# Expert 0 of a mixture layer from the raw input, and the experts' second bias on VectorE

## The chip, the cores and the metric

The kernel runs on the 8 NeuronCores of one Trainium2 chip, each core with one of the 8 images of the batch (256 tokens of 96 channels) and the same weights. There is no traffic between cores. The metric is device microseconds of the slowest core, the median over runs.

## The reference, cut to what matters

Four layers follow one another: a spectral one with its MLP, a convolutional one with its MLP, an attention with a binarised MLP, and an attention with a mixture of four experts. The change touches the last one:

```python
t = t + attention(_ln_t(t))                       # second attention, bias b_proj
x = _ln_t(t)                                      # (t - mean) / sqrt(var + 1e-5), no gain, no bias
probs  = softmax(x @ gate_w + gate_b)             # 4 experts
mask   = one_hot(top_k(probs, 2)).sum()
masked = probs * mask / (sum(probs * mask) + 1e-9)
h = gelu(einsum('bsd,edh->ebsh', x, w1) + b1, approximate=False)   # 96 -> 384, all four experts
y = einsum('ebsh,ehd->ebsd', h, w2) + b2                           # 384 -> 96
t = t + einsum('bse,ebsd->bsd', masked, y)
```

## The kernel before

Each core holds its 256 tokens as two halves of 128 (t = 0, 1), token on partition, channel on the free axis (X). There is no loop over tiles beyond that: the program is written out, one queue per engine (TensorE "pe", ScalarE "act", VectorE "dve", GpSimd "pool", SyncE for the loads), and counting semaphores order the queues. Each queue runs strictly in the order in which it is written. All weights come in a few packs at the start; the last pack is "l3". All data is fp32, so that each product is two passes, two instructions in the trace.

A norm goes like this. VectorE takes statistics (bn_stats L936, bn_aggr L939), GpSimd raises the variance to -0.5 (rstd, L1318), VectorE subtracts and multiplies (normed, L947). TensorE turns both halves (L350) into two banks, ScalarE copies half 0 (L786) and VectorE half 1 (L960) to normed_t, channel on partition. While the norm is on its way, TensorE runs filler products on a tile of zeros (keep_warm, L340).

The two attentions avoid this wait. They turn X itself (L560), and queries and keys come from centred weights: the matrix "centre" (identity minus 1/96) times the weights (L383), copied back by ScalarE (L795), takes the mean out. The scale rstd is turned and spread over the partitions (L568), copied by ScalarE (r_wide, L872), and multiplied in by VectorE (L1152). ScalarE loads the table of Exp ahead of each attention and that of Gelu behind it, each time with an idle activation (L790).

In the mixture layer (norm MO) all four experts and the gate start from normed_t. TensorE makes the gate product (L721) and expert 0's first product by halves (L724), then for each expert e the first product of e + 1 (L735, three tiles of 128 hidden units) and the second product of e (L744). ScalarE applies Gelu with the first bias (L921). The first products use three banks in turn, so each waits for the Gelu of three tiles before. VectorE computes the gates in twelve steps (L1272 to L1295) with one power on GpSimd between them, and adds each expert's output times its gate to X (L1302). The second bias is a product too: TensorE turns the gates (L751), ScalarE copies them, TensorE multiplies them with b2 (L758), and VectorE adds the result to X (L1308) behind expert 2.

Ahead of the second attention, at the end of the binarised MLP, TensorE spreads a maximum (L681) and runs five fillers; VectorE makes the new X (L1253), from which that attention starts.

Of the kernel before, what the change touches and what calls it, by code (L numbers as in the profile page):

```python
# [17 lines left out]
ALU = mybir.AluOpType  # L18
ACT = mybir.ActivationFunctionType
# [3 lines left out]
HH, WW, C = 16, 16, 96  # L23
P = 128
TOK = HH * WW
HALVES = TOK // P
HID = 4 * C
HT = HID // P
# [28 lines left out]
UP_FIRST, UP_REST = (0, 1), (2,)  # L57
# [27 lines left out]
UP_XS, UP_L0, UP_CONV, UP_L1, UP_A2, UP_F2, UP_A3 = range(1, 8)  # L85
# [13 lines left out]
           "b_out": C, "n2_g": 1, "n2_b": 1, "w1": HID, "b1": HT, "w2": HT * C, "b2": C},  # L99
    "l2": {"w_qkv": QKV_W, "w_proj": C, "qw1": HID, "qw2": HT * C, "qb1": HT, "qb2": C, "top": 1, "low": 1},  # L100
    "l3": {"w_qkv": QKV_W, "w_proj": C, "b_proj": C, "gate_w": NE, "gate_b": NE, "rank": 2 * NE * NE,
           "e_b1": NE * HT, "e_b2": C, "e_w1": NE * HID, "e_w2": NE * HT * C},
}
WROWS = C + NB
TAP_ROWS = 9
# [13 lines left out]
def build_program(nc):  # L119
# [6 lines left out]
    with ctx:  # L126
        def sb(name, shape, dt=F32):
            return ctx.enter_context(nc.sbuf_tensor(name, shape, dt))

        def sem(name):  # L130
            return ctx.enter_context(nc.semaphore(name))

        psum = ctx.enter_context(nc.psum_tensor("psum", [P, 8, 512], F32))


        X = sb("X", [P, HALVES, C])
        pack = {n: sb(f"pack_{n}_sb", [PACK_ROWS[n], spots(w)[1]]) for n, w in PACKS.items()}
# [20 lines left out]
        e_w1 = part("l3", "e_w1", C).rearrange("p (e h) -> p e h", e=NE)  # L158
# [5 lines left out]
        ident = ident_sb[:, :]  # L164
# [21 lines left out]
        mixed_t = sb("mixed_t", [C, 2, TOK])  # L186
        scaled_out, column_sums = sb("scaled_out", [C, 2, C]), sb("column_sums", [P, 2, C])
        x_biased, shift, x_mixed = (sb(n, [P, HALVES, C]) for n in ("x_biased", "shift", "x_mixed"))
        hidden = sb("hidden", [P, NE, HT, TOK])
        raw_t, qk_t, r_wide = sb("raw_t", [C, TOK]), sb("qk_t", [P, 2, 2, TOK]), sb("r_wide", [P, TOK])  # L190
        nmax = sb("nmax", [P, HALVES, NH])
# [13 lines left out]
        gates, gates_t = sb("gates", [P, HALVES, NE]), sb("gates_t", [NE, TOK])  # L205
        warm = sb("warm", [P, WARM], BF16)
        idle = sb("idle", [P, 2])

# [52 lines left out]
        gates_t_filled, gates_turned, gate_bias_filled = sem("gates_t_filled"), sem("gates_turned"), sem("gate_bias_filled")  # L261
        eup_filled, ehidden_ready, edown_filled = sem("eup_filled"), sem("ehidden_ready"), sem("edown_filled")
        e_added = sem("e_added")

        half = lambda t, n=P: slice(P * t, P * t + n)

# [67 lines left out]
        def _(pe):  # L334
            mm = nc.tensor.matmul

            def keep_warm(n, bank):

                for _ in range(n):
                    mm(psum[0:WARM, bank, :], warm[:, :], warm[:, :].unsqueeze(1).broadcast_to([P, 512 // WARM, WARM]), start=True, stop=True)  # L340
# [377 lines left out]
            def gate_or_up(k, t):  # L718

                if k < 0:  # L720
                    signalled(mm(psum[:, GATE_BANK, NE * t:NE * t + NE], normed_t[:, half(t)], part("l3", "gate_w", C),  # L721
                                 start=True, stop=True), t, gate_filled)
                else:
                    signalled(mm(psum[:, k, half(t)], e_w1[:, 0, half(k)], normed_t[:, half(t)], start=True, stop=True),  # L724
                              t, eup_filled)

            by_halves(MO, (-1, *UP_FIRST), gate_or_up, UP_REST)

            def expert_up(e):
                for k in range(HT):  # L730
                    n = HT * e + k
                    if n >= EUP_BANKS:

                        pe.wait_ge(ehidden_ready, n - EUP_BANKS + 1)
                    mm(psum[:, n % EUP_BANKS, 0:TOK], e_w1[:, e, half(k)], normed_t[:, :], start=True, stop=True  # L735
                       ).then_inc(eup_filled, 1)

            def expert_down(e):
# [9 lines left out]
            def turn_gates():  # L748
                pe.wait_ge(gate_step, GATE_STEPS)
                for t in range(HALVES):  # L750
                    ins = nc.tensor.transpose(psum[0:NE, GATE_BANK, half(t)], gates[:, t, :], ident)  # L751
                ins.then_inc(gates_t_filled, 1)

            def gate_bias():

                pe.wait_ge(gates_turned, 1)
                for t in range(HALVES):
                    ins = mm(psum[:, GATE_BANK, C * t:C * t + C], gates_t[:, half(t)], part("l3", "e_b2", NE),  # L758
                             start=True, stop=True)
                ins.then_inc(gate_bias_filled, 1)  # L760

            for e in range(NE):
                if e + 1 < NE:
                    expert_up(e + 1)
                if e == 1:
                    turn_gates()
                expert_down(e)
                if e == 2:
                    gate_bias()

        @block_ctx.scalar
        def _(act):
# [140 lines left out]
                nc.scalar.activation(qh[:, k, cols], qy1[:, k, cols], ACT.Gelu, scale=qscale[:, 0:1]).then_inc(qh_ready, 1)  # L913

            act.wait_ge(pack_loaded["l3"], 16)
            attention_act(1, A3)
            turned_half(MO)
            for n in range(NE * HT):
                e, k = divmod(n, HT)
                act.wait_ge(eup_filled, n + 1)  # L920
                nc.scalar.activation(hidden[:, e, k, :], psum[:, n % EUP_BANKS, 0:TOK], ACT.Gelu,  # L921
                                     bias=e_b1[:, e, k:k + 1]).then_inc(ehidden_ready, 1)
                if n == 2 * HT:
                    act.wait_ge(gates_t_filled, 1)
                    nc.scalar.activation(gates_t[:, :], psum[0:NE, GATE_BANK, 0:TOK], ACT.Copy).then_inc(gates_turned, 1)

        @block_ctx.vector
        def _(dve):
# [365 lines left out]
            gate(nc.vector.reciprocal(gate1[:, :], gate1[:, :]))  # L1294
            gate(nc.vector.tensor_tensor(gates[:, :, :], gates[:, :, :], spread_e, ALU.mult))  # L1295
            assert steps[0] == GATE_STEPS
            for e in range(NE):
                for t in range(HALVES):
                    dve.wait_ge(edown_filled, HALVES * e + t + 1)
                    if e:  # L1300
                        dve.wait_ge(e_added, HALVES * (e - 1) + t + 1)
# [3 lines left out]
                if e == 2:  # L1305
                    dve.wait_ge(gate_bias_filled, 1)
                    dve.wait_ge(e_added, HALVES * (e + 1))
                    nc.vector.tensor_tensor(X[:, :, :], psum[:, GATE_BANK, 0:HALVES * C].rearrange("p (t c) -> p t c", t=HALVES),  # L1308
                                            X[:, :, :], ALU.add).then_inc(x_updated, 1)
                    dve.wait_ge(x_updated, HALVES * UP_A3 + 1)  # L1310

        @block_ctx.gpsimd
        def _(pool):
# [187 lines left out]
```

## Time and profile before

| | |
|---|---|
| median of 3 runs | 98.07 us (97.9 to 98.49) |
| profiled execution | 97.95 us, span of core 5 96.2 us (other cores 95.3 to 96.1) |
| TensorE busy | 86.0 us (89%), 610 instructions |
| VectorE busy | 58.7 us (61%), 202 instructions |
| ScalarE busy | 42.7 us (44%), 129 instructions |
| GpSimd busy | 25.4 us (26%), 56 instructions |
| DMA | 6.32 MB |

The span runs from the first to the last instruction of a core, and the time of an execution is some 1.75 us longer. A matmul's row holds its way through the array too, so that rows in a stream overlap, and the busy share of TensorE is an upper limit of its use. Fillers count as busy. The mixture layer takes about the last 15 us, the second attention the 13 us ahead of it.

### The profile page before, as it was taken

The numbers are of one execution on the slowest core, as the hardware profiler recorded it, in microseconds if no ns is written. First come the engines' busy times: TensorE is split into PE (matmuls) and PEld (weight loads), VectorE is DVE, ScalarE is ACT, GpSimd is POOL, SyncE is SP. The second block draws the span as 40 slices with busy tenths as digits, with TensorE's granted clock in tenths as the row PEclk, the third lists the DMA queues.
The fourth block names the chain that finished last, engine by engine and source line by source line (L and its number), as shares of the span: only waits on it lengthen the run. The fifth ranks groups of instructions, "written<-read, shape, count | busy, mean of one in ns | idle before, by whom it ended". The sixth has DMA issues, their size and how long they took to land.

```text
span 96.2 us, 1731 instructions; the slowest of 8 cores (95.3 to 96.2 us)
## 1 busy us (share of the span) xinstructions
PE 86.0 (89%) x610; PEld 60.6 (63%) x610; DVE 58.7 (61%) x202; ACT 42.7 (44%) x129; POOL 25.4 (26%) x56
## 2 busy tenths in 40 slices
PE   5969999999999998999789889799878988999990
PEld 2348465678479883975565557364546644999980
DVE  3428893585774577554998466839389837651241
ACT  4324363015620034581797830571269862556500
POOL 7412899250730134040002040002400204330000
PEclk9999999999999999999999999999999999999998
DMA  1989999984000000000000000000000000000001
GB/s 42 112 266 243 252 357 397 356 332 187 0 3 0 0 7 0 0 0 0 3 0 7 0 0 0 0 0 0 3 3 7 0 0 0 0 0 0 7 0 41
DMA packets 2052, 6.32 MB, mean 66 GB/s; under 512 B 490, under 2 KB 755, under 8 KB 1915
## 3 DMA queue, kind: packets, MB, share of 16 engines
q1 hardware_dynamic: 2025, 6.20, 21.7%
q8 instruction: 5, 0.08, 0.4%
q14 instruction: 4, 0.03, 0.1%
q10 hardware_dynamic: 18, 0.01, 0.0%
HBM read 6.10 MB, written 0.10 MB: 64 GB/s over the span
## 4 chain that ended last, share of the span: by engine, by line
PE 59%; DVE 14%; ACT 12%; DMA 5%; POOL 3%; issue 3%; SPq 0%; POOLq 0%; DVEq 0%
ACT probs L895 10%; PE psum L744 6%; DMA pack_dft_sb<-pack_dft 5%; PE psum L735 4%; PE psum L511 4%; PE psum L340 3%; PE psum L390 3%; POOL rstd L1318 3%; PE psum L630 3%; PE psum L398 3%; DVE normed L947 3%; PE psum L409 2%; PE psum L350 2%; PE psum L419 2%; PE psum L429 2%
## 5 line engine op out<-in xcount | busy, mean ns | idle before, releaser
L1318 POOL TENSOR_TENSOR rstd<-moments,exponent 128x1 f32<-128x1 f32 x18 | 9.9, 559 | 34.6 <-DVE moments L939 14.7
L340 PE MATMUL psum<-warm 128*64 128x512 bf16 x43 | 14.1, 452 | 1.0 <-POOL warm L1329 1.0
L895 ACT ACTIVATE probs<-psum,nmax 128x128 f32<-128x128 f32 (+1 forms) x24 | 9.7, 427 | 4.2 <-DVE nmax L1170 4.2
L340 PEld LDWEIGHTS psum<-warm 128*64 128x64 bf16 x43 | 4.6, 126 | 7.1 <-issue 4.1
L1170 DVE TENSOR_REDUCE nmax<-psum 128x1 f32<-128x128 f32 (+1 forms) x24 | 6.7, 349 | 1.6 <-PE psum L597 1.6
L790 ACT ACT_TABLE_LOAD x5 | 6.4, 1283 | 1.5 <-PEq L1496 1.4
L921 ACT ACTIVATE hidden<-psum,pack_l_sb 128x256 f32<-128x256 f32 x12 | 5.2, 470 | 3.5 <-PE psum L735 2.0
L621 PE MATMUL psum<-ident,probs 128*128 128x128 f32 x36 | 5.9, 288 | 0.7 <-ACT probs L895 0.5
L744 PE MATMUL psum<-pack_l_sb,hidden 128*128 128x96 f32 x48 | 6.0, 275 | 0.0
L744 PEld LDWEIGHTS psum<-pack_l_sb,hidden 128*128 128x128 f32 x48 | 5.8, 192 | 0.2
L1387 POOL COPY rec_wide<-rec 128x64 f32<-128x64 f32 (+1 forms) x6 | 1.4, 254 | 16.4 <-DVE rec L1183 16.4
L1353 POOL TENSOR_TENSOR by_im<-pack_w_sb,spectrum_im 96x576 f32<-96x576 f32 (+1 forms) x4 | 5.0, 1258 | 2.8 <-ACT spectrum_im L818 2.5
L597 PE MATMUL psum<-qk_t 32*128 32x128 f32 (+1 forms) x48 | 4.3, 365 | 1.6 <-DVE qk_t L1163 1.3
L1302 DVE SCALAR_TENSOR_TENSOR X<-psum,gates,X 128x96 f32<-128x96 f32 x8 | 2.4, 317 | 5.1 <-PE psum L744 5.0
L621 PEld LDWEIGHTS psum<-ident,probs 128*128 128x128 f32 x36 | 3.8, 141 | 2.7 <-ACT probs L895 1.9
L1177 DVE COPY probs_t<-psum 128x384 f32<-128x384 f32 x10 | 5.1, 541 | 0.6 <-PE psum L621 0.6
L895 ACT ACTIVATION_READ_ACCUMULATOR probs<-psum,nmax 128x1 f32 x24 | 5.1, 212 | 0.0
L735 PE MATMUL psum<-normed_t,pack_l_sb 96*128 96x256 f32 x18 | 4.5, 388 | 0.0
L1012 DVE TENSOR_TENSOR by_re<-pack_w_sb,psum 104x576 f32<-104x576 f32 (+1 forms) x5 | 4.2, 868 | 0.4 <-DMA pack_w_sb<-pack_w 0.4
L350 PE MATMUL psum<-ident,normed 128*96 128x128 f32 x10 | 3.1, 309 | 1.5 <-DVE normed L947 1.4
L597 PEld LDWEIGHTS psum<-qk_t 32*128 32x128 f32 x48 | 2.3, 183 | 3.0 <-DVE qk_t L1163 2.1
L511 PE MATMUL psum<-tap_w,pieces 97*128 97x192 f32 x24 | 4.2, 330 | 0.0
(207 smaller groups left out, 178.7 us busy)
## 6 DMA issues: line engine op xcount, KB each, us to landing
pack_l_sb<-pack_l SPq DMA_DIRECT2D x1, 1754.0 KB, 17.2
pack_l_sb<-pack_l SPq DMA_DIRECT2D x1, 837.5 KB, 11.1
pack_w_sb<-pack_w SPq DMA_DIRECT2D x3, 234.0 KB
pack_l_sb<-pack_l SPq DMA_DIRECT2D x1, 674.5 KB, 13.2
pack_w_sb<-pack_w SPq DMA_DIRECT2D x1, 468.0 KB
pack_l_sb<-pack_l SPq DMA_DIRECT2D x1, 385.0 KB, 9.4
pack_m_sb<-pack_m SPq DMA_DIRECT2D x1, 337.5 KB, 9.5
pack_dft_sb<-pack_dft SPq DMA_DIRECT2D x1, 295.0 KB, 4.9
```

Of the source, the lines that this page charges most:

```text
L340: mm(psum[0:WARM, bank, :], warm[:, :], warm[:, :].unsqueeze(1).broadcast_to([P, 512 // WARM, WARM]), start=True, stop=True)
L511: ins = mm(psum[:, PIECE_BANKS[k], 0:INNER], pieces[:, k, dy:dy + HH, :].rearrange("p y x -> p (y x)"), tap_w[:, k, dy, :], start=(dy == 0 ...
L597: ins = mm(psum[:, SCORE_BANKS[h], cols], qk_t[rows, u, 0, half(part_of)], qk_t[rows, u, 1, moving], start=False, stop=(part_of > 0))
L621: ins = nc.tensor.transpose(psum[:, PROBS_TURN[h], half(n)], probs[:, h, half(n)], ident)
L735: mm(psum[:, n % EUP_BANKS, 0:TOK], e_w1[:, e, half(k)], normed_t[:, :], start=True, stop=True).then_inc(eup_filled, 1)
L744: ins = mm(psum[:, edown_bank(e, t), 0:C], hidden[:, e, k, half(t)], e_w2[:, e, k, :], start=(k == 0), stop=(k == HT - 1))
L790: nc.scalar.activation(idle[:, 1:2], idle[:, 0:1], f)
L895: ins = nc.scalar.activation(probs[:, h, cols], psum[:, SCORE_BANKS[h], cols], ACT.Exp, bias=nmax[:, t, h:h + 1], accum_out=prob_sums[:, t ...
L921: nc.scalar.activation(hidden[:, e, k, :], psum[:, n % EUP_BANKS, 0:TOK], ACT.Gelu, bias=e_b1[:, e, k:k + 1]).then_inc(ehidden_ready, 1)
L1170: ins = nc.vector.tensor_reduce(nmax[:, t, h:h + 1], psum[:, SCORE_BANKS[h], cols], AX.X, ALU.max, negate=True)
L1177: nc.vector.tensor_copy(probs_t[:, h, :], psum[:, PROBS_TURN[h], 0:BLOCKS]).then_inc(probs_dve, 1)
L1318: nc.gpsimd.tensor_tensor(rstd[:, l, t:t + 1], moments[:, l, t, 1:2], exponent[:, t:t + 1], ALU.pow).then_inc(rstd_ready, 1)
```

## The change

Expert 0's first product takes raw X (e_raw) and centred weights (w_first) instead of normed_t, so that it needs neither the mean nor rstd. Its weights are centred by a product ahead of the second attention, in the place of two fillers, and copied by ScalarE ahead of Exp's table load. X is now written from PSUM by ScalarE, not VectorE. TensorE turns X and rstd beside normed, makes expert 0's first product by halves between these transposes, and only then the gate product. VectorE multiplies the three tiles of expert 0 by the spread rstd (e_r) into SBUF (e_scaled), and Gelu reads that. Expert 1's first product takes one bank that is free and two that the multiplies free. The gate transposes, the ScalarE copy and the bias product are gone: b2 is loaded on all partitions (288 more columns in pack "l3"), and VectorE adds gate times b2 for each expert and half, those of experts 0 and 1 behind the adds of expert 0, expert 2's behind expert 1, expert 3's behind expert 2.

```diff
+BIASES_BEHIND = {0: (0, 1), 1: (2,), 2: (3,)}
-           "e_b1": NE * HT, "e_b2": C, ...
+           "e_b1": NE * HT, "e_b2": NE * C, ...
+        FIRST_BANK, FIRST_UP, ER_BANKS = 0, (0, 1, 4), (6, 7)
+        eup_bank = lambda n: FIRST_UP[n] if n < HT else (2, 0, 1)[n % EUP_BANKS]
 # TensorE, ahead of the second attention
-            keep_warm(5, 4)
+            mm(psum[0:C, FIRST_BANK, 0:HID], part("l1", "centre", C), e_w1[:, 0, :], start=True, stop=True).then_inc(first_filled, 1)
+            keep_warm(3, 4)
+            pe.wait_ge(first_centred, 1)
             attention(1, A3)
-            turn(MO)
-            (gate_or_up, by_halves over normed_t)
+            turn_raw_mo(0)
+            keep_warm(1, 0)
+            turn_raw_mo(1)
+            spread_mo(0)
+            pe.wait_ge(eraw_copied, 1)
+            first_up(0, 0)
+            first_up(1, 0)
+            pe.wait_ge(normed_ready, normed_no(MO, 0))
+            first_up(2, 0)
+            turn_mo(0)
+            spread_mo(1)
+            pe.wait_ge(eraw_copied, 2)
+            for k in range(HT):
+                first_up(k, 1)
+            turn_mo(1)
+            pe.wait_ge(er_copied, 2)
+            for t in range(HALVES):
+                turned(t, MO)
+                ins = mm(psum[:, GATE_BANK, ...], normed_t[:, half(t)], part("l3", "gate_w", C), ...)
+            ins.then_inc(gate_filled, 1)
             def expert_up(e):
-                    if n >= EUP_BANKS:
+                    if n >= 2 * HT:
                         pe.wait_ge(ehidden_ready, n - EUP_BANKS + 1)
+                    elif n > HT:
+                        pe.wait_ge(e_scaled_ready, n - HT)
-                if e == 1:
-                    turn_gates()
                 expert_down(e)
-                if e == 2:
-                    gate_bias()
 # ScalarE
+            act.wait_ge(first_filled, 1)
+            nc.scalar.activation(w_first[:, :], psum[0:C, FIRST_BANK, 0:HID], ACT.Copy).then_inc(first_centred, 1)
             attention_act(1, A3)
-            turned_half(MO)
+            for t in range(HALVES):
+                act.wait_ge(stats_ready, HALVES * MO + t + 1)
+                nc.scalar.activation(X[:, t, :], psum[:, PROJ_BANK + t, 0:C], ACT.Copy).then_inc(x_updated, 1)
+            (e_raw of half 0 and 1, e_r of half 0, normed_t of half 0, e_r of half 1: a copy each)
 # VectorE
-            norm_update(MO, PROJ_BANK, proj_filled, 1)
-            turned_half(MO)
+            (statistics of both halves, normed of both halves, the copy of normed_t of half 1)
+            dve.wait_ge(er_copied, HALVES)
+            for k in range(HT):
+                dve.wait_ge(eup_filled, k + 1)
+                nc.vector.tensor_tensor(e_scaled[:, k, :], psum[:, FIRST_UP[k], 0:TOK], e_r[:, :], ALU.mult
+                                        ).then_inc(e_scaled_ready, 1)
 # VectorE, behind the two adds of expert e
+                for b in BIASES_BEHIND.get(e, ()):
+                    for t in range(HALVES):
+                        dve.wait_ge(e_added, HALVES * e + t + 1)
+                        if b != BIASES_BEHIND[e][0]:
+                            dve.wait_ge(e_bias_added, HALVES * (b - 1) + t + 1)
+                        nc.vector.scalar_tensor_tensor(X[:, t, :], e_b2[:, b, :], gates[:, t, b:b + 1], X[:, t, :],
+                                                       ALU.mult, ALU.add).then_inc(e_bias_added, 1)
```

## Rows read from the trace of the kernel before

**Rows 1.** The list of cores: span and mean granted TensorE clock.
```profile
core 5: 96.2 us, clock 0.997
```
**Rows 2.** The page's 40 equal slices: granted TensorE clock and DMA, in tenths.
```profile
PEclk9999999999999999999999999999999999999998
...
DMA  1989999984000000000000000000000000000001
```
**Rows 3.** The chain that ended last, from 79 us: start, us, what.
```profile
83.54 1.46 PE psum L735 x6
84.99 1.31 PE psum L744 x12
86.31 1.32 PE psum L735 x6
87.63 0.22 PE psum L751 x2
...
91.80 0.61 PE psum L758 x4
92.41 1.52 PE psum L744 x12
...
93.96 0.32 DVE X L1302
```
**Rows 4.** The timeline, 78 to 87 us: start, us, instruction, idle before and releaser.
```profile
79.22 0.27 DVE L936 BATCH_NORM_STATS2 stats<-psum 128x6 f32<-128x96 f32 x1 [0.36 <-PE psum L675]
...
79.47 0.20 ACT L790 ACTIVATE idle<-idle 128x1 f32<-128x1 f32 x1
...
79.79 1.07 POOL L1318 TENSOR_TENSOR rstd<-moments,exponent 128x1 f32<-128x1 f32 x2 [2.98 <-DVE moments L939]
...
81.68 0.29 DVE L960 COPY normed_t<-psum 96x128 f32<-96x128 f32 x1 [0.41 <-PE psum L350]
...
82.40 1.14 PE L724 MATMUL psum<-normed_t,pack_l_sb 96*128 96x128 f32 x8
82.58 0.17 DVE L1272 TENSOR_TENSOR score<-psum,pack_l_sb 128x8 f32<-128x8 f32 x1 [0.61 <-PE psum L721]
...
82.91 2.60 ACT L921 ACTIVATE hidden<-psum,pack_l_sb 128x256 f32<-128x256 f32 x6 [1.47 <-PE psum L724]
...
83.43 1.56 PE L735 MATMUL psum<-normed_t,pack_l_sb 96*128 96x256 f32 x6
...
86.14 0.54 DVE L1302 SCALAR_TENSOR_TENSOR X<-psum,gates,X 128x96 f32<-128x96 f32 x2
```
**Rows 5.** The timeline, 62 to 70 us.
```profile
62.88 1.28 ACT L790 ACT_TABLE_LOAD   x1
...
64.08 0.32 PE L681 MATMUL psum<-ident,qmax 128*128 128x128 f32 x1
...
66.38 0.27 ACT L869 ACTIVATE raw_t<-psum 96x128 f32<-96x128 f32 x1 [2.01 <-PE psum L560]
...
67.91 0.32 PE L568 MATMUL psum<-ident,rstd 128*128 128x128 f32 x1 [0.26 <-POOL rstd L1318]
...
68.78 0.42 DVE L1152 TENSOR_TENSOR qk_t<-psum,r_wide 128x256 f32<-128x256 f32 x1 [0.37 <-PE psum L575]
```
**Rows 6.** Three lines' instructions: duration ns min/median/max, first and last start us, forms.
```profile
L1253 DVE SCALAR_TENSOR_TENSOR X<-qy,pack_l_sb,X x2: 277/298/319, 65.7 to 66.4; 128x96 f32<-128x96 f32 x2
...
L383 PE MATMUL psum<-pack_l_sb x4: 564/567/568, 23.7 to 36.1; 96*96 96x480 f32 x4
...
L795 ACT ACTIVATE pack_l_sb<-psum x2: 567/567/567, 24.7 to 36.8; 96x480 f32<-96x480 f32 x2
```
**Rows 7.** ScalarE's timeline in the first attention.
```profile
40.80 1.28 ACT L790 ACT_TABLE_LOAD   x1
...
42.37 0.27 ACT L869 ACTIVATE raw_t<-psum 96x128 f32<-96x128 f32 x1
```
**Rows 8.** Core 6, window: us, busy PE, PEld, DVE, ACT, POOL, PEclk, DMA share, GB/s.
```profile
94.00:95.30 1.30, 0.00 (x0) 0.00 (x0) 0.00 (x0) 0.00 (x0) 0.00 (x0) 0.54 0.14 38
```

More of the change, by code:

```diff
@@ L188, in build_program @@
         x_biased, shift, x_mixed = (sb(n, [P, HALVES, C]) for n in ("x_biased", "shift", "x_mixed"))
+        w_first, e_raw, e_r = sb("w_first", [C, HID]), sb("e_raw", [C, TOK]), sb("e_r", [P, TOK])
+        e_scaled = sb("e_scaled", [P, HT, TOK])
         hidden = sb("hidden", [P, NE, HT, TOK])
@@ L204, in build_program @@
         cmp_a, cmp_b = sb("cmp_a", [P, HALVES, NE * NE]), sb("cmp_b", [P, HALVES, NE * NE])
-        gates, gates_t = sb("gates", [P, HALVES, NE]), sb("gates_t", [NE, TOK])
+        gates = sb("gates", [P, HALVES, NE])
         warm = sb("warm", [P, WARM], BF16)
@@ L260, in build_program @@
         gate_filled, gate_step, gate_exp_ready = sem("gate_filled"), sem("gate_step"), sem("gate_exp_ready")
-        gates_t_filled, gates_turned, gate_bias_filled = sem("gates_t_filled"), sem("gates_turned"), sem("gate_bias_filled")
         eup_filled, ehidden_ready, edown_filled = sem("eup_filled"), sem("ehidden_ready"), sem("edown_filled")
-        e_added = sem("e_added")
+        e_added, e_bias_added = sem("e_added"), sem("e_bias_added")
+        first_filled, first_centred, eraw_filled, eraw_copied, er_filled, er_copied, e_scaled_ready = (sem(n) for n in (
+            "first_filled", "first_centred", "eraw_filled", "eraw_copied", "er_filled", "er_copied", "e_scaled_ready"))
         half = lambda t, n=P: slice(P * t, P * t + n)
@@ L710, in _ @@
             spread(1, QSPREAD_BANKS[1])
-            keep_warm(5, 4)
+            mm(psum[0:C, FIRST_BANK, 0:HID], part("l1", "centre", C), e_w1[:, 0, :], start=True, stop=True).then_inc(first_filled, 1)
+            keep_warm(3, 4)
+            pe.wait_ge(first_centred, 1)
             attention(1, A3)
-            turn(MO)
[L718 to L725, printed above, removed]
@@ L727, in _, with turn_raw_mo, turn_mo @@
-            by_halves(MO, (-1, *UP_FIRST), gate_or_up, UP_REST)
+            def turn_raw_mo(t):
+                pe.wait_ge(x_updated, HALVES * (UP_A3 - 1) + t + 1)
+                nc.tensor.transpose(psum[0:C, turn_banks[MO][t], half(0)], X[:, t, :], ident).then_inc(eraw_filled, 1)
+            def turn_mo(t):
+                pe.wait_ge(normed_ready, normed_no(MO, t))
+                nc.tensor.transpose(psum[0:C, turn_banks[MO][t], half(1)], normed[:, t, :], ident).then_inc(turn_filled, 1)
@@ new lines, in spread_mo, with first_up @@
+            def spread_mo(t):
+                pe.wait_ge(rstd_ready, HALVES * MO + t + 1)
+                nc.tensor.transpose(psum[:, ER_BANKS[t], 0:P], rstd[:, MO, t:t + 1].broadcast_to([P, P]), ident
+                                    ).then_inc(er_filled, 1)
+            def first_up(k, t):
+                signalled(mm(psum[:, FIRST_UP[k], half(t)], w_first[:, half(k)], e_raw[:, half(t)], start=True, stop=True),
+                          t, eup_filled)
+            turn_raw_mo(0)
+            keep_warm(1, 0)
@@ new lines, in _ @@
+            turn_raw_mo(1)
[14 more added lines that the diff above has]
+                turned(t, MO)
+                ins = mm(psum[:, GATE_BANK, NE * t:NE * t + NE], normed_t[:, half(t)], part("l3", "gate_w", C),
+                         start=True, stop=True)
@@ L731, in expert_up @@
                     n = HT * e + k
-                    if n >= EUP_BANKS:
+                    if n >= 2 * HT:
                         pe.wait_ge(ehidden_ready, n - EUP_BANKS + 1)
-                    mm(psum[:, n % EUP_BANKS, 0:TOK], e_w1[:, e, half(k)], normed_t[:, :], start=True, stop=True
+                    elif n > HT:
+                        pe.wait_ge(e_scaled_ready, n - HT)
+                    mm(psum[:, eup_bank(n), 0:TOK], e_w1[:, e, half(k)], normed_t[:, :], start=True, stop=True
                        ).then_inc(eup_filled, 1)
@@ L746, in expert_down @@
                     ins.then_inc(edown_filled, 1)
[L748 to L760, printed above, removed]
             for e in range(NE):
@@ L915, in _ @@
             act.wait_ge(pack_loaded["l3"], 16)
+            act.wait_ge(first_filled, 1)
+            nc.scalar.activation(w_first[:, :], psum[0:C, FIRST_BANK, 0:HID], ACT.Copy).then_inc(first_centred, 1)
             attention_act(1, A3)
-            turned_half(MO)
+            for t in range(HALVES):
+                act.wait_ge(stats_ready, HALVES * MO + t + 1)
+                nc.scalar.activation(X[:, t, :], psum[:, PROJ_BANK + t, 0:C], ACT.Copy).then_inc(x_updated, 1)
+            for t in range(HALVES):
+                act.wait_ge(eraw_filled, t + 1)
+                nc.scalar.activation(e_raw[:, half(t)], psum[0:C, turn_banks[MO][t], half(0)], ACT.Copy).then_inc(eraw_copied, 1)
+            for t in range(HALVES):
+                act.wait_ge(er_filled, t + 1)
+                nc.scalar.activation(e_r[:, half(t)], psum[:, ER_BANKS[t], 0:P], ACT.Copy).then_inc(er_copied, 1)
+                if t == 0:
+                    act.wait_ge(turn_filled, turn_no(MO, 0))
+                    nc.scalar.activation(normed_t[:, half(0)], psum[0:C, turn_banks[MO][0], half(1)], ACT.Copy
+                                         ).then_inc(turned_act, 1)
             for n in range(NE * HT):
                 e, k = divmod(n, HT)
-                act.wait_ge(eup_filled, n + 1)
-                nc.scalar.activation(hidden[:, e, k, :], psum[:, n % EUP_BANKS, 0:TOK], ACT.Gelu,
+                if e:
+                    act.wait_ge(eup_filled, n + 1)
+                else:
+                    act.wait_ge(e_scaled_ready, n + 1)
+                nc.scalar.activation(hidden[:, e, k, :], psum[:, eup_bank(n), 0:TOK] if e else e_scaled[:, k, :], ACT.Gelu,
                                      bias=e_b1[:, e, k:k + 1]).then_inc(ehidden_ready, 1)
-                if n == 2 * HT:
-                    act.wait_ge(gates_t_filled, 1)
-                    nc.scalar.activation(gates_t[:, :], psum[0:NE, GATE_BANK, 0:TOK], ACT.Copy).then_inc(gates_turned, 1)
         @block_ctx.vector
@@ L1258, in _ @@
             attention_dve(1, A3)
-            norm_update(MO, PROJ_BANK, proj_filled, 1)
-            turned_half(MO)
+            for t in range(HALVES):
+                dve.wait_ge(proj_filled, HALVES + t + 1)
+                nc.vector.bn_stats(stats[:, MO, t, 0:6], psum[:, PROJ_BANK + t, 0:C]).then_inc(stats_ready, 1)
+                dve.wait_ge(stats_ready, HALVES * MO + t + 1)
+                nc.vector.bn_aggr(moments[:, MO, t, :], stats[:, MO, t, :]).then_inc(moments_ready, 1)
+            for t in range(HALVES):
+                dve.wait_ge(x_updated, HALVES * (UP_A3 - 1) + t + 1)
+                dve.wait_ge(rstd_ready, HALVES * MO + t + 1)
+                nc.vector.tensor_scalar(normed[:, t, :], psum[:, PROJ_BANK + t, 0:C], moments[:, MO, t, 0:1],
+                                        rstd[:, MO, t:t + 1], ALU.subtract, ALU.mult).then_inc(normed_ready, 1)
+            dve.wait_ge(turn_filled, turn_no(MO, 1))
+            nc.vector.tensor_copy(normed_t[:, half(1)], psum[0:C, turn_banks[MO][1], half(1)]).then_inc(turned_dve, 1)
+            dve.wait_ge(er_copied, HALVES)
[3 more added lines that the diff above has]
+                                        ).then_inc(e_scaled_ready, 1)
             steps = [0]
@@ L1296, in _ @@
             assert steps[0] == GATE_STEPS
+            e_b2 = part("l3", "e_b2").rearrange("p (e c) -> p e c", e=NE)
             for e in range(NE):
@@ L1304, in _ @@
                                                    ).then_inc(e_added, 1)
[L1305 to L1310, printed above, removed]
+                for b in BIASES_BEHIND.get(e, ()):
+                    for t in range(HALVES):
+                        dve.wait_ge(e_added, HALVES * e + t + 1)
[3 more added lines that the diff above has]
+                                                       ALU.mult, ALU.add).then_inc(e_bias_added, 1)
         @block_ctx.gpsimd
@@ L1483 @@
                     "b_proj": rows(a["L3_attn_b_proj"]), "gate_w": a["L3_ffn_gate_w"], "gate_b": rows(a["L3_ffn_gate_b"]),
-                    "e_b1": a["L3_ffn_b1"].reshape(NE, HT, P).transpose(2, 0, 1).reshape(P, -1), "e_b2": a["L3_ffn_b2"],
+                    "e_b1": a["L3_ffn_b1"].reshape(NE, HT, P).transpose(2, 0, 1).reshape(P, -1), "e_b2": rows(a["L3_ffn_b2"]),
                     "e_w1": a["L3_ffn_w1"].transpose(1, 0, 2).reshape(C, -1),
```

4 lines of the change are left out of this document (2 added, 2 removed).

## The prediction

> **What bounds the kernel now.** I started from the list of cores: core 5 is the longest, 96.2 us [rows 1]. The profiled execution took 97.95 us, so 1.75 us lie around the span; the median of the three timed runs is 98.07 us. The sum below is made against 97.95, and the 0.12 us is added at the end. The slices of the page show TensorE's granted clock in the top tenth in every slice but the last [rows 2], so every TensorE row below is one at 2.4 GHz.
>
> Then the chain of waits, from the last norm's moments to the end [rows 3]. After 83.54 us it is TensorE alone, one product after another, until the last add of 0.32 us on VectorE. Each expert costs 1.32 us for its first product (six instructions of 256 columns) and 1.31 us for its second (twelve). Among them stand 0.22 us for turning the gates and 0.61 us for the product with the second bias. So this stage is bound by TensorE's amount of work, and what leaves its queue there is won whole, as long as its inputs still come in time. Ahead of it the chain goes through VectorE, GpSimd's power and the transposes; the timeline shows TensorE there with filler and waits [rows 4].
>
> The change also touches a second place, the start of the second attention block, and there the timeline [rows 5] tells who is late: ScalarE loads its table at 62.88 us and has long been idle when it copies raw_t at 66.38.
>
> **Part one, the gate transposes and the bias product.** Removed from TensorE: 0.22 + 0.61 = 0.83 us, all on the chain [rows 3]. The ScalarE copy of the turned gates and the VectorE add go too; neither is on it. The bias comes back as eight adds on VectorE, 128 x 96, all operands in SBUF. The nearest form is the add of L1253, 277 to 319 ns [rows 6]; two adds in a row took 0.54 us together at 0.32 each [rows 4], so one more costs some 0.22 to 0.3 us of queue. I take 0.25, and 0.35 (0.32 and a wake-up) as the far end, since the adds of one half hang on each other.
>
> **Part two, expert 0 from the raw input.** I follow the new order on each engine with durations of this trace.
> ScalarE is free at 79.67 us, after its idle activation [rows 4]. The first statistics are done at 79.49, so it copies X of half 0 at 79.65 to 79.90 (0.27 us is what 96 x 128 takes [rows 5]; 128 x 96 is a little less), and half 1 to 80.14. VectorE no longer copies X, but its second normalisation waits for GpSimd's second power, done at 80.86 [rows 4], so nothing is won there.
> TensorE turns X of half 0 at 79.94 (a transpose's output is there 0.32 us after its start [rows 5]), does one filler of about 0.22, turns half 1 at 80.30 and spreads rstd of half 0 at 80.43. ScalarE has the first half of e_raw at 80.56. Three first products of half 0 are six instructions of 0.13 us (eight of them start in 82.40 to 83.43 [rows 4]), 80.62 to 81.40; then the transposes of normed and of rstd of half 1; then six more instructions, 81.66 to 82.44; then the last transpose, whose output is there at 82.75. VectorE copies it in 0.29 us [rows 4], to 83.08. The gate product follows, and the first product of expert 1 starts at about 83.27, where it started at 83.43 before [rows 4]: 0.16 us won. All of expert 0's first product has moved ahead of normed_t, but the stretch into which it goes was not empty: transposes of X and rstd now stand there too, and the transpose of half 1 waits behind the products instead of running at 81.33.
> Before, TensorE took 1.46 us over expert 1's six instructions instead of 1.32 [rows 3]: it waited there for Gelu, because their banks were those of expert 0. Now a VectorE multiply empties the banks. The nearest row is the multiply of 128 x 256 from PSUM at 0.42 us [rows 5]: three from 83.10 end at about 84.4. The banks come free in time, and the last Gelu of expert 0 ends some 0.45 us behind (six of them ran in 2.60 us [rows 4]), at 84.9. The second product of expert 0 starts at 84.59 and needs that at 85.03. So this wait goes as well, 0.1 us more, with 0.13 us to spare.
> Together with part one: 0.83 + 0.16 + 0.1 = 1.1 us. Bounds: where the multiplies take 0.5 us, Gelu comes late and 0.9 is left; where the transposes flow better, 1.25.
>
> **VectorE's cover.** The gates wait behind the three multiplies. From their first step at 82.58 to the first add at 86.14 they took 3.56 us, with GpSimd's power in them [rows 4]; from 84.42 they let the first add go at 87.98 instead. Two adds end at 88.5, four biases at 89.5, expert 1's adds and bias at 90.6. Expert 2's second half is there at 91.37, and with its add and the two last biases VectorE is free at 92.2, where expert 3's first half comes at 92.05. TensorE waits for these adds ahead of the second products of experts 2 and 3, with 1 us to spare each. The last add starts with TensorE's end. So the bias adds cost nothing, with 0.6 us of cover.
>
> **Part three, centring expert 0's weights.** TensorE loses two of five fillers (L340) and gets a product of 96 x 384; the nearest, 96 x 480, is two instructions of 0.567 us whose starts lie 0.40 apart (480 columns at the 1.2 a ns of the 256 in 0.22 us, [rows 3, 6]), so this one starts at about 64.28, behind the spread of 64.08 [rows 5], and ends at 65.09. ScalarE's copy lies between 0.27 us for 128 columns and 0.567 for 480 [rows 5, 6], linearly 0.49: to 65.62. TensorE waits for it ahead of two masks, and X of half 0 comes at about 66.0 (its transpose, read by raw_t at 66.38, starts 0.35 ahead of that), so the masks fit in between: no loss. But the copy stands ahead of the load of Exp's table in ScalarE's queue. That load now runs from 65.64 to 66.92 (1.28 us, [rows 5]), the idle activation to 67.13, and raw_t starts at 67.05 to 67.2 instead of 66.38. Behind raw_t, TensorE's queue is in order: X of half 1, the first queries and keys, the spread of rstd 0, all 0.6 to 0.7 us later. The second spread, at 67.91, was held by GpSimd's second power [rows 5], and 0.5 us of the delay falls into that cover. Followed on: the second spread at 68.07 to 68.22, ScalarE's two r_wide copies (0.27 us each, as raw_t [rows 5]) to 68.57 and 68.78 at best, the first multiply to 69.04, the second right behind it, where it started at 68.78 [rows 5]. The loss is 0.25 to 0.42 us. I take 0.33. The attention behind it is a chain and hands this on.
> The larger pack (288 more columns of 512 B, 147 KB) is the last load, and its first reader is the second centring, at about 36 us [rows 6], while the DMA engines fall idle after ten of forty slices, 24 us [rows 2]; hidden.
>
> **A rule beside the row.** In the first attention the load ran from 40.80 to 42.08 us and raw_t started at 42.37 [rows 7], with the idle activation of 0.20 us between: nothing but the rows' own times stands behind a load. The Trainium skill (ScalarE: Activation LUTs, What ACT_TABLE_LOAD costs) counts a drain of about 1380 ns on top, 2.66 us for each switch of set. By the row raw_t is late by 0.7 us; by the page's figure it would be late by some 2.1. I go by the row.
>
> **The sum.** 97.95 - 1.1 + 0.33 = 97.18; with the 0.12, 97.3 us, 0.8% below before. A measurement of this kernel tells no less than about 1% from no change, so this counts as the same, close to the border.
>
> **Rivals.**
> 1. The centring hides wholly: the table load or the copy is quicker than I place it, or the chain has more slack. Then 98.07 - 1.1 = 97.0, and with the upper bound of the gain 96.8: faster by over 1%. For it: 0.5 of 0.7 us is covered already. Against: the queues are in order, and each start follows from a row.
> 2. VectorE becomes the bound at the end. With 0.35 us for each of sixteen adds from 87.98 the last one ends at 93.6 instead of 93.2 (93.96 + 0.32 - 1.1): 97.7 us. For it: the adds of one half are serial. Against: two of them overlapped by 0.1 us.
> 3. The early start does nothing: TensorE comes no sooner to expert 1, since transposes and copies fill what was freed. Left are 0.83 and the loss of part three: 98.07 - 0.83 + 0.33 = 97.6 us.
> 4. A table load that something waits for holds ScalarE for longer than its row. Its price from the rows: raw_t started 0.29 us behind the load, which leaves 0.09 for it; only if a load behind a fresh copy were held for the length of one more load, 1.28 us, would it give 97.3 + 1.3 = 98.6 us. The page named above has such a term.
> 5. Slower: TensorE's clock falls in the last stage, because the five fillers of the last norm are now one filler and short pieces with waits between. The only low clock of this trace is behind the last product, 0.54 in core 6's last stretch, with no TensorE work in it [rows 8]. At 1.2 GHz a first and a second product, 2.63 us, would take as much again: one expert at that clock gives 97.3 + 2.6 = 99.9 us. It decides from half an expert on (1.3 us), which takes the gain away. Against it: the waits of this and of every earlier stage left the clock alone [rows 2], and more than half of the stretch stays filled.
>
> **How the numbers follow.** Forecast 0.50, rival 1 0.27, rival 2 0.10, rival 3 0.05, rival 4 0.04, rival 5 0.04. Faster by over 1% is rival 1 and the lowest tenth of the forecast's spread, 0.32; slower by over 1% is rival 5 and the top of rival 4, 0.06; the rest 0.62. The forecast's own range is 96.9 (1.25 won, 0.25 lost, some noise) to 97.6; with rival 1 below and rivals 2 and 3 above, the range is 96.7 to 97.9, and rivals 4 and 5 lie outside it.
>
> **What the changed profile would show.** Right: the chain from expert 1 on without a gap on TensorE and with no transposes or bias in it, the first product of expert 1 some 0.16 us earlier against the last moments, VectorE's gates nearly 2 us later and its last add still released by TensorE; in the second attention a table load that ends near 66.9 us and a second qk multiply 0.25 to 0.42 us later against the raw norm. Wrong: VectorE idle before the last adds for less than 0.2 us, ScalarE's Gelu of expert 0 as releaser of TensorE, a raw_t that still starts at 66.4, or a granted clock below 1 ahead of the last product.

## The result and the profile after

The changed kernel takes 96.94 us (median of 4 runs, 96.55 to 96.98) against 98.17 us for the kernel before in the same comparison (97.9 to 98.49). The ratio is 0.987, interval 0.9838 to 0.9902: faster by 1.3%. The time lies in the forecast's range of 96.7 to 97.9 us. The likeliest case, "within 1%", did not come; "faster by over 1%", to which the prediction gave 0.32, did.

The profiled execution took 96.95 us, the span of its slowest core (core 1) is 95.2 us. The first fence is the page after: its span, TensorE's busy time, and the clock in 40 slices.

```profile
span 95.2 us, 1739 instructions; the slowest of 8 cores (94.5 to 95.2 us)
...
PE 82.9 (87%) x604; PEld 58.7 (62%) x604; DVE 61.0 (64%) x210; ACT 43.9 (46%) x135; POOL 25.5 (27%) x56
...
PEclk9999999999999999999999999999999999999999
```

The clock is full to the end, as in [rows 2]. The two profiles come from different cores, but by chance the second spread starts at 64.08 us in both [rows 5], so that times can be compared directly from there. These are rows of the chain before (core 5) for the start of the second attention, from the new X to the first maxima (start, us, what).

```profile
65.66 0.33 DVE X L1253
...
67.31 0.55 POOL rstd L1318
...
68.78 0.44 DVE qk_t L1152
...
70.01 0.61 DVE nmax L1170 x2
```

And this is the chain after (core 1), from the centring to the same maxima.

```profile
64.14 0.25 PE psum L687
64.40 0.66 PE psum L717 x2
...
65.14 0.49 ACT w_first L939
...
65.65 1.28 ACT L812
...
66.94 0.20 ACT idle L812
67.15 0.17 ACT raw_t L891
...
68.33 0.29 ACT r_wide L894
...
68.64 0.44 DVE qk_t L1188
...
70.29 0.61 DVE nmax L1206 x2
```

What the chain led through before, VectorE's new X and GpSimd's powers, is gone from it: it now goes through ScalarE's copy and its table load. The multiply pair starts at 68.64 and the second of the two follows without a gap, so the maxima start 0.28 us later, at 70.29 for 70.01. And this is the chain of the last stage, which answers to [rows 3].

```profile
79.76 0.20 ACT idle L812
79.97 0.15 ACT X L943
...
80.16 0.31 PE psum L727
80.47 0.33 PE psum L346
80.80 0.24 PE psum L727
81.05 0.11 PE psum L737
81.16 0.67 PE psum L742 x6
81.83 0.11 PE psum L732
81.94 0.11 PE psum L737
82.05 0.67 PE psum L742 x6
82.72 0.12 PE psum L732
...
82.86 0.30 DVE normed_t L1306
...
83.21 0.38 PE psum L763 x2
83.59 1.40 PE psum L775 x6
84.99 1.31 PE psum L784 x12
86.30 1.32 PE psum L775 x6
...
90.27 2.67 PE psum L784 x24
92.93 0.02 issue
92.96 0.32 DVE X L1354
```

From expert 1's first product on there is TensorE alone, with nothing between the products. To see where the time went in all cores, I took four stretches from the timelines, bounded by the starts of five instructions: the second spread of the binarised MLP, the first maximum of the second attention (as the chain has it), the first statistics of the last norm, expert 1's first product, and the last add. In microseconds, the median of the eight cores; within one kernel no core departs from it by more than about 0.02 (the sum by up to 0.04).

| kernel | spread to maxima | to statistics | to expert 1 | to last add | sum | change |
|---|---|---|---|---|---|---|
| before | 5.94 | 9.21 | 4.22 | 10.53 | 29.89 | |
| changed | 6.21 | 9.21 | 3.94 | 9.51 | 28.86 | -1.03 |

What lies ahead of the second spread is not repeatable in this way: it starts between 63.19 and 64.08 us in the eight cores before and between 63.40 and 64.08 after, with means of 63.6 and 63.7. In the profiled executions of e3 and e5 below, which were slow ones, one core came to this spread as late as 65.64 and 65.94 us, and its stretches are still those of the other cores. The stretches say what the change does (1.03 us, 1.05% of 98.17); the remaining 0.2 us of the median's difference are within the interval.

### The profile page after: what moved, and what is told of

Read it like the earlier page. It is cut to its first block, busy times and chain, and to the rows that moved or that the text cites. A ratio compares the mean times of both kernels' runs of the same rounds, so it can differ in the third digit from the quotient of the medians.

```text
span 95.2 us, 1739 instructions; the slowest of 8 cores (94.5 to 95.2 us)
## 1 busy us (share of the span) xinstructions
PE 82.9 (87%) x604; PEld 58.7 (62%) x604; DVE 61.0 (64%) x210; ACT 43.9 (46%) x135; POOL 25.5 (27%) x56
## 4 chain that ended last, share of the span: by engine, by line
PE 54%; ACT 16%; DVE 12%; DMA 9%; issue 3%; SPq 2%; POOL 2%; DVEq 0%; POOLq 0%; ACTq 0%
ACT probs L917 10%; DMA pack_w_sb<-pack_w 9%; PE psum L784 6%; PE psum L517 4%; PE psum L775 4%; PE psum L396 3%; PE psum L404 3%; ACT L812 3%; PE psum L636 2%; PE psum L346 2%; PE psum L603 2%; PE psum L435 2%; DVE normed L983 2%; PE psum L532 2%; PE psum L494 2%
## 5 line engine op out<-in xcount | busy, mean ns | idle before, releaser
L346 PE MATMUL psum<-warm 128*64 128x512 bf16 x37 | 11.7, 430 | 1.0 <-POOL warm L1382 1.0
L346 PEld LDWEIGHTS psum<-warm 128*64 128x64 bf16 x37 | 3.8, 121 | 6.5 <-issue 3.7
L960 ACT ACTIVATE hidden<-psum,pack_l_sb 128x256 f32<-128x256 f32 x9 | 3.9, 471 | 2.2 <-PE psum L775 2.2
L517 PEld LDWEIGHTS psum<-tap_w,pieces 97*128 97x128 f32 x24 | 3.9, 190 | 0.4 <-issue 0.4
L935 ACT ACTIVATE qh<-qy,qscale 128x128 f32<-128x128 f32 (+1 forms) x4 | 1.7, 457 | 4.1 <-DVE qscale L1248 4.1
```

What stands on the lines that cost most here:

```text
L517: ins = mm(psum[:, PIECE_BANKS[k], 0:INNER], pieces[:, k, dy:dy + HH, :].rearrange("p y x -> p (y x)"), tap_w[:, k, dy, :], start=(dy == 0 ...
```

## The experiments

Each was compared with the kernel before. The table extends the one above; the ratio has its 95% interval.

| kernel | ratio | maxima | statistics | expert 1 | last add | sum |
|---|---|---|---|---|---|---|
| e1 bias alone | 0.9909 (0.9883 to 0.9935) | 5.94 | 9.20 | 4.22 | 9.53 | 28.88 |
| e2 expert 0 alone | 1.001 (0.9992 to 1.0028) | 6.21 | 9.20 | 3.94 | 10.67 | 30.03 |
| e3 load first | 0.9858 (0.9821 to 0.9895) | 5.94 | 9.21 | 3.94 | 9.51 | 28.59 |
| e4 centre early | 0.9872 (0.9843 to 0.9902) | 5.93 | 9.21 | 3.94 | 9.51 | 28.59 |
| e5 no filler | 0.9887 (0.9863 to 0.9911) | 6.21 | 9.21 | 3.88 | 9.51 | 28.80 |
| e6 turn sooner | 0.9859 (0.9835 to 0.9884) | 6.21 | 9.21 | 3.52 | 9.51 | 28.45 |
| e7 biases last | 1.0034 (1.0014 to 1.0054) | 6.21 | 9.21 | 3.94 | 10.45 | 29.81 |
| e8 biases first | 0.989 (0.985 to 0.9929) | 6.21 | 9.21 | 3.94 | 9.50 | 28.86 |
| e9 combined | 0.9847 (0.9827 to 0.9866) | 5.94 | 9.21 | 3.46 | 9.51 | 28.11 |
| e10 extra multiply | 0.9872 (0.9826 to 0.9918) | 6.21 | 9.21 | 3.94 | 9.54 | 28.90 |

In e7 the last add stands in one row with the add ahead of it (x2), and its start is the end of that row less the 0.31 to 0.32 us of one add.

### The two halves of the change, each alone (e1, e2)

e1 is the kernel before with these edits:

```diff
-                if e == 1:
-                    turn_gates()
                 expert_down(e)
-                if e == 2:
-                    gate_bias()
+ (VectorE: the eight bias adds of the changed kernel, b2 on all partitions)
- (ScalarE's copy of the turned gates, VectorE's add of the bias product)
```

> The kernel before with only the second bias moved to VectorE (gate transposes, ScalarE copy and bias product gone). Theory: what leaves TensorE is won whole; in the traces before and after, the last second product ends 0.22 us (transposes) and 0.77 us (bias product with the gap around it) sooner, so 0.99 us, ratio 0.990. Rival: only the issue time of the chain, 0.83 us, ratio 0.9915, and the rest of the difference comes from expert 0's new banks. Rival: VectorE's eight adds become late here, gain under 0.5 us.

The last stretch fell from 10.53 to 9.53 us, nothing else moved. That is the theory's 0.99 us, not the 0.83 of the two chain rows, and it comes without expert 0's new banks. The chain of e1's core 0 shows the last two second products run together:

```profile
88.79 1.32 PE psum L736 x6
90.11 2.67 PE psum L745 x24
```

Before, the same 24 instructions and the bias product took 1.31 + 0.61 + 1.52 = 3.44 us [rows 3], 0.77 more. The bias product's own row is 0.61; the group behind it took 1.52, where 2.67 - 1.31 = 1.36 is left for it here. What holds it for 0.16 us is not settled; no run took it apart.

e2 is the changed kernel with the other half undone:

```diff
                 if e + 1 < NE:
                     expert_up(e + 1)
+                if e == 1:
+                    turn_gates()
                 expert_down(e)
+                if e == 2:
+                    gate_bias()
- (VectorE: the eight bias adds)
```

> The changed kernel with the second bias back on TensorE (gate transposes, ScalarE copy, bias product). Theory: expert 0's part wins 0.29 us in the last stage and loses 0.29 us ahead of the second attention, so it stands as the kernel before, ratio 1.000. Rival: the gates come 1.5 us later here and the transposes of the gates in TensorE's queue wait for them, so the kernel is slower than before by 0.5 to 1.5 us, ratio 1.005 to 1.015.

Expert 0's part as it was written nets nothing: 0.27 us lost ahead of the second attention, 0.28 won ahead of expert 1, and a ratio of 1.001. The rival was right in kind and too large in size: the last stretch is 10.67 instead of 10.53. The gates are later now, and with their transposes in TensorE's queue that shows (chain of core 0):

```profile
86.07 1.32 PE psum L776 x6
87.39 0.01 issue
87.41 0.38 PE psum L792 x2
87.79 1.31 PE psum L785 x12
```

The two transposes take 0.38 us of the chain instead of 0.22 [rows 3]: TensorE had to wait until the gates were there, at 87.35 (the last gate step starts at 87.18 and takes 0.17). So the two halves belong together in one way: with the bias on VectorE nobody on TensorE needs the gates early. The sums fit this: -1.01 (e1) and +0.14 (e2) would give -0.87, and together they give -1.03, 0.16 more, which is what the late transposes cost in e2.

### What costs 0.27 us ahead of the second attention (e3, e4)

e3 turns one order round on ScalarE, e4 moves product and copy to a place where ScalarE is idle.

```diff
# e3
-            nc.scalar.activation(w_first[:, :], ...).then_inc(first_centred, 1)
             attention_act(1, A3)         # begins with load_table(ACT.Exp)
+ (the same copy inside it, right behind load_table(ACT.Exp))
# e4: TensorE behind spread(0, ...); ScalarE ahead of the binarised MLP's first Gelu
-            keep_warm(5, 4)
+            mm(psum[0:C, 4, 0:HID], part("l1", "centre", C), e_w1[:, 0, :], ...)
+            keep_warm(3, 3)
  (at the old place, behind the second spread, five fillers again)
```

> The changed kernel with one order turned round: ScalarE loads the table of Exp first and copies the centred weights behind it. Theory: the loss of 0.29 us ahead of the second attention is the place of the load behind the copy; it goes wholly, raw_t starts at 66.4 us again and the ratio falls by 0.003, to 0.984. Rival: TensorE's product and its wait for the copy cost it; then raw_t still starts late and the ratio stays at 0.987.

> The changed kernel with the centring product and its copy one step earlier, in the place of two fillers behind the first spread of the binarised MLP, where ScalarE is idle for 4 us. Theory: as with the load first, 0.29 us are won, ratio 0.984, raw_t at 66.4 us. Rival: the product holds the first spread's readers or the second products there, and the gain is lost, ratio 0.987 or more.

Both give the 0.27 us back, to the hundredth: 5.94 and 5.93 us as before the change, and 28.59 in sum. In e3 the product in the place of two fillers and TensorE's wait for the copy both stayed, so these cost nothing; it was the table load, which stood behind the copy in ScalarE's queue. These are ScalarE's rows of e3, core 1, beside which [rows 5] and the chain after can be laid:

```profile
62.84 1.28 ACT L812 ACT_TABLE_LOAD   x1
...
65.05 0.49 ACT L892 ACTIVATE w_first<-psum 96x384 f32<-96x384 f32 x1 [0.71 <-PE psum L717]
...
66.36 0.27 ACT L894 ACTIVATE raw_t<-psum 96x128 f32<-96x128 f32 x1 [0.82 <-PE psum L566]
```

The median hardly shows it (0.9858 and 0.9872 for 0.987), since 0.27 us is within every interval here. The stretches, which agree in eight cores, carry this verdict.

### What bounds the stretch up to expert 1 (e5, e6)

```diff
# e5
             turn_raw_mo(0)
-            keep_warm(1, 0)
             turn_raw_mo(1)
# e6
-            for k in range(HT):
-                first_up(k, 1)
-            turn_mo(1)
+            first_up(0, 1)
+            turn_mo(1)
+            for k in range(1, HT):
+                first_up(k, 1)
```

> The changed kernel without its one filler between the two transposes of X in the last norm. In all cores of the changed kernel 3.94 us lie between the last statistics and expert 1's first product. Theory: the filler stands on the chain; without it the second transpose starts as ScalarE's copy of X is there, and what bounds next is the first e_raw copy: 0.16 us less, 3.78 us, and 9.50 us behind it as before. Rival (the forecast's clock rival): with less on TensorE the granted clock falls in the last stage, and the 9.50 us grow by 1 us or more.

> The changed kernel with the transpose of normed, half 1, right behind the first tile of expert 0's half 1 instead of behind all three. Theory: VectorE's copy then runs beside the two other tiles, TensorE's wait of 0.26 us and the transpose's way disappear, and expert 1 starts 0.3 us sooner: 3.64 us from the last statistics, 9.50 behind it, ratio lower by 0.003. Rival: VectorE's multiplies start no sooner, since they need the third tile, so that expert 0's second product waits for Gelu and 9.50 becomes 9.7 to 9.8: nothing won.

The filler was on the chain with 0.33 us, but its removal won 0.06 and not 0.16: the next wait stood right behind it, ScalarE's copies of X and e_raw. The rows of e5, core 1, show the second transpose of X waiting for X, and both copies of e_raw running from 80.70 to 81.30 us, while the first product loads its weights, e_raw of half 0, at 81.03.

```profile
80.68 0.12 PEld L727 LDWEIGHTS psum<-ident,X 128*96 128x96 f32 x1 [0.20 <-ACT X L942]
...
80.70 0.60 ACT L945 ACTIVATE e_raw<-psum 96x128 f32<-96x128 f32 x2
...
81.03 0.74 PEld L742 LDWEIGHTS psum<-e_raw,w_first 96*128 96x128 f32 x6
```

The clock did not fall: the last stretch is 9.50 or 9.51 us in all cores. The transpose sooner won 0.42 us, more than expected, and the last stretch did not give it back. The chain of e6, core 4:

```profile
82.01 0.22 PE psum L742 x2
82.23 0.11 PE psum L732
82.34 0.45 PE psum L742 x4
82.79 0.34 PE psum L764 x4
83.13 1.40 PE psum L776 x6
```

VectorE's copy of normed_t, 0.30 us of the chain after, and the gate product's late half are now beside or right behind products, with no wait between.

### How much VectorE covers (e7, e8, e10)

```diff
# e7
+BIASES_BEHIND = {2: (0, 1, 2, 3)}
# e8
+BIASES_BEHIND = {0: (0, 1, 2, 3)}
# e10
+            nc.vector.tensor_tensor(extra[:, :], psum[:, FIRST_UP[0], 0:TOK], e_r[:, :], ALU.mult)
             for k in range(HT):
                 (the three multiplies of expert 0)
```

> The changed kernel with all eight bias adds behind the adds of expert 2 (in the changed kernel 4 stand behind expert 0, 2 behind expert 1, 2 behind expert 2). Theory: VectorE's queue becomes the bound at the end: 8 adds at 0.25 us from 91.85 to 93.85, then expert 3's two, so that the last add starts at about 94.1 instead of 92.96, 10.6 us behind expert 1's start instead of 9.50, and the ratio is 0.998. Rival: bias adds are free wherever they stand, 9.50 us.

With all bias adds behind expert 2 the last stretch grew by 0.94 us, a little less than the 1.1 expected. (The 10.23 us that the expectation of e8 below names for this run is the start of the last two adds, not of the last one.) VectorE's timeline of core 7:

```profile
91.54 0.32 DVE L1356 SCALAR_TENSOR_TENSOR X<-psum,gates,X 128x96 f32<-128x96 f32 x1 [0.35 <-PE psum L784]
91.78 1.91 DVE L1364 SCALAR_TENSOR_TENSOR X<-pack_l_sb,gates,X 128x96 f32<-128x96 f32 x8
93.61 0.54 DVE L1356 SCALAR_TENSOR_TENSOR X<-psum,gates,X 128x96 f32<-128x96 f32 x2
```

At 0.31 each, eight adds in 1.91 us start 0.23 apart, the last two 0.22, where the expectation had 0.25; and the group starts at 91.78, 0.24 behind the start of the add ahead of it. TensorE releases nothing any more in the last rows; VectorE is the bound.

The whole is then slower than before the change, 1.0034, although the stretches give 29.81 us against 29.89. The rest lies behind the last add. There the two halves of the result are stored, and now that the last two adds follow at 0.22 us the second store stands behind the first: the pair of stores ends 0.62 us behind the last add (core 7), before it was 0.37 (core 5). From the end of the last add to the end of the span it is 2.25 us here (median of the cores, 2.15 to 2.28) against 1.92 before (1.89 to 2.00). That makes -0.08 + 0.33 = +0.25 us, a ratio of 1.0025, within the interval.

> The changed kernel with all eight bias adds behind the adds of expert 0. With them behind expert 2, 10.23 us lay between expert 1's start and the last add instead of 9.51. Theory: VectorE is idle for some microseconds in the last stage, and only where the adds stand counts: ahead of expert 1 they are covered, 9.51 us again. Rival: TensorE's wait for expert 0's and 1's adds ahead of the later second products is then met late, 9.7 us or more.

Behind expert 0 the same eight adds cost nothing (9.50). It is the place that counts, not the number.

> The changed kernel with one more multiply of 128 x 256 on VectorE ahead of the three of expert 0 (its result is not used): 0.36 us later for the Gelus of expert 0, for the two banks that expert 1 takes over, and for the gates. Theory by the rows of the changed kernel: the last Gelu of expert 0 has 0.4 us or more of cover, and nothing moves: 3.94 and 9.51 us. Rival, the forecast's cover of 0.13 us: expert 0's second product waits, 9.51 becomes 9.7.

One more multiply cost 0.03 to 0.04 us (9.54 for 9.51, in every core 9.53 to 9.55), in the chain mostly at expert 0's second product, 1.34 us for 1.31. The three multiplies of the changed kernel last 0.408 us each and 1.07 together, so they start 0.33 apart, and the extra one made Gelu and the banks 0.33 us late. The cover of expert 0's products is then some 0.29 us: under the theory's 0.4, and over the forecast's 0.13.

### The three improvements together (e9)

> The changed kernel with the table load first, without the filler and with the transpose sooner. Theory: the three are in different waits and add: 0.28 + 0.16 + 0.3 = 0.74 us less from the second spread to the last add, 28.14 us instead of 28.88, ratio 0.980. Rival: without the filler and with the transpose sooner TensorE comes to the same next wait, the second half of e_raw or Gelu, and only 0.5 us are won.

The stretches add up: 0.27 + 0.06 + 0.42 = 0.75 us, measured 28.86 - 28.11 = 0.75. The kernel takes 96.54 us (96.47 to 96.89), ratio 0.9847 (0.9827 to 0.9866), 0.4 us under the changed kernel by the medians; the intervals of the two ratios overlap, so that the stretches carry this verdict too. It is the fastest of this study; the expected 0.980 was not reached in the medians, and by the stretches it is 1.78 us, 0.982.

## Why the prediction was right or wrong

**Direction and main mechanisms: right.** TensorE's work in the last stage bounds it, and the bias work is won whole (e1). The table load behind the copy costs part of its length (e3). VectorE's adds are covered where the change puts them. The clock stayed up and no load held ScalarE beyond its row: the idle activation starts 0.01 us behind the load in the chain after, and raw_t 0.11 us behind the start of that (66.94 and 67.05). The Trainium skill (ScalarE: Activation LUTs, What ACT_TABLE_LOAD costs) counts 2.66 us for a switch; the trace disagrees: the load took 1.28 us and nothing came on top, and the measurement decides.

**Size: too small.** The sum was -0.77 us, the stretches give -1.03, the medians -1.23. That took the time over the border of 1%, to the lower end of the forecast's own range (96.9 to 97.6). The terms:

| term | forecast | measured |
|---|---|---|
| gate transposes and bias product | -0.83 | -0.99 (0.22 and 0.77, e1) |
| expert 1 starts sooner | -0.16 | -0.28 |
| Gelu's wait in expert 1's product | -0.1 | -0.02 |
| centring ahead of the attention | +0.33 | +0.27 |

The largest miss is the first term. Its step read the bias product's own row in the chain, 0.61 us, as its price. The group behind it, 1.52 us against 1.31 for every other one [rows 3], was there to be read; I put that down to the end of the last product and did not ask how much of 0.21 us that end takes. Even so, 1.52 in a chain of 1.31s is no proof; e1 gave it.

The second miss is the step that counted twelve instructions at 0.13 us. In the chain after, six take 0.67 us, 0.11 each. The row that I read has eight starting within 1.03 us, up to expert 1's product [rows 4]; the second products at 0.11 each stood in [rows 3]. Twelve at 0.02 are 0.24; what lay ahead of them came some 0.1 later than forecast, and 0.12 came out. That lateness is the filler's. The first transpose of X started at 80.16 in the profile after, 79.87 on the clock of before (statistics at 79.51 and 79.22), and the forecast had 79.94; the filler, put at 0.22 us, held the chain for 0.33, so that the second transpose started at 80.44 and not 80.30. Why the same form took 0.13 before and 0.11 after was not taken apart.

The third, Gelu's wait, failed in the step that read 1.46 against 1.32 us as a wait for Gelu. After the change, with the banks free in time, the same row is 1.40. So Gelu can have held it for 0.06 us at most, and from start to start the product takes 1.40 before and 1.38 after (83.43 to 84.83, 83.45 to 84.83). This step had the mechanism wrong, and not only the size.

Part three was followed on with the right rows: the copy took 0.487 us (forecast 0.49), the load started at 65.65 (65.64), raw_t at 67.05 (67.05 to 67.2), the second multiply right behind the first. The loss is at the lower end of the bounds given. The three multiplies of expert 0 took 1.07 us, forecast 1.3; four bias adds took 1.00, as forecast.

Two signs came out otherwise than the prediction had them, without a price in the sum. The gates came not nearly 2 us later but 1.2 (first add at 87.61, 87.32 on the clock of before, for 86.14), as the three multiplies started and ended sooner. And VectorE's cover at the end was smaller than the 0.6 us forecast. Its rows in the profile after:

```profile
91.85 0.54 DVE L1362 SCALAR_TENSOR_TENSOR X<-pack_l_sb,gates,X 128x96 f32<-128x96 f32 x2
92.31 0.31 DVE L1354 SCALAR_TENSOR_TENSOR X<-psum,gates,X 128x96 f32<-128x96 f32 x1
92.96 0.32 DVE L1354 SCALAR_TENSOR_TENSOR X<-psum,gates,X 128x96 f32<-128x96 f32 x1 [0.34 <-PE psum L784]
```

The last add still waits for TensorE, but the add ahead of it follows the biases without a wait. Had the last one followed at 0.22 us, it would have started at 92.53 instead of 92.96: 0.43 us of cover. e7 bears this out: six more adds at 0.23 us are 1.38, less 0.43 gives 0.95, and 0.94 was measured.

**The rivals.** "The centring hides wholly" gives nearly the right time for the wrong reason: it did not hide (e3). "VectorE becomes the bound" is what e7 shows, from a place of the adds that the change did not choose. "The early start does nothing" is false for the last stretch and true for the balance: as written, expert 0's part pays as much as it wins (e2). The clock rival had no support in any run, not even without the last norm's one filler (e5).

## What to carry to other kernels

Where one engine's work bounds a stage, remove its instructions rather than its waits, and read the price from the groups on both sides of them, not from their own row. Before work is put into another queue "where it is idle", look at what that queue does next: here a copy of 0.49 us was free and a table load pushed behind it cost 0.27. A second transpose or copy belongs between the products that cover it, not behind the last of them.

## What was not expected of the hardware

Neighbouring adds overlap: VectorE's bias adds last 0.312 us each and start 0.23 us apart (eight in 1.91). Neighbours belong to different halves here. The add on which one depends is the one before the last, and that had ended some 0.15 us earlier (0.46 less 0.31), so these rows do not show two dependent adds overlapping. And from one fixed point of the program on, the eight cores of a kernel agree to 0.04 us of their median over the 28 to 30 us up to the last add. In the profile before, the spans differ by 0.9 us between the cores, and so do the starts of the second spread (63.19 to 64.08): the spread between cores arises ahead of that point. What causes it there was not looked into.
